# Moving y's normalisation to the end of a chunk's slots and turning y onto four PSUM banks at once

**Trace summary.** One profiled execution on the slowest core, in us unless ns is written; L12 is line 12 of the kernel. 1 busy time (PEld: TensorE's weight loads), 2 busy tenths in 40 slices (PEclk: granted clock), 3 DMA queues, 4 the chain that ended last, 5 costly groups with the idle time before them and its releaser, 6 DMA issues. The chain is left out here.

```text
span 2318.0 us, 30275 instructions
## 1 busy us (share of the span) xinstructions
PE 2045.3 (88%) x9152; PEld 1312.9 (57%) x9152; DVE 2134.0 (92%) x3024; ACT 1660.3 (72%) x2520; POOL 2002.0 (86%) x1641
## 2 busy tenths in 40 slices
PE   7669989899898989989898998989899898987968
PEld 4346565656555555655655656565555556555554
DVE  4999999999999999999999999999999999998950
ACT  5657777777777777787777777777777777776622
POOL 4777999989999998999989899998989999898944
PEclk8759999999999999999999999999999999998979
DMA  5111211211122121112211121111112111111201
GB/s 145 33 37 44 71 55 61 60 56 55 56 65 61 54 63 53 60 55 65 64 54 58 56 61 56 64 60 56 51 58 72 55 60 51 56 55 46 78 14 46
DMA packets 92994, 134.26 MB, mean 58 GB/s; under 512 B 12048, under 2 KB 43024, under 8 KB 92832
## 3 DMA queue, kind: packets, MB, share of 16 engines
q1 hardware_dynamic: 92832, 132.34, 18.3%
HBM read 123.13 MB, written 9.18 MB: 57 GB/s over the span
## 5 line engine op out<-in xcount | busy, mean ns | idle before, releaser
L868 DVE TENSOR_TENSOR_SCAN h<-d_a,carry,d_bu 128x512 f32<-128x512 f32 x1024 | 1259.4, 1267 | 53.5 <-ACT d_a L651 49.2
L1146 POOL TENSOR_TENSOR d_bu<-delta_u,b_rows 128x1024 f32<-128x1024 f32 x512 | 1202.5, 2359 | 4.2
L651 ACT ACTIVATE d_a<-delta,a_neg 128x512 f32<-128x512 f32 x1024 | 696.4, 689 | 440.1 <-DVE h L868 434.6
L474 PE MATMUL ht<-ident,h 128*128 128x128 f32 x4096 | 599.7, 290 | 115.4 <-DVE y_t L881 96.7
L474 PEld LDWEIGHTS ht<-ident,h 128*128 128x128 f32 x4096 | 491.9, 148 | 349.4 <-issue 111.4
L881 DVE SCALAR_TENSOR_TENSOR y_t<-ht,c_t,y_t 128x512 f32<-128x512 f32 x864 | 599.1, 735 | 0.5
L551 PE MATMUL ring<-x_t,w_gate_sb 128*128 128x512 f32 x640 | 313.0, 618 | 22.9 <-ACT delta L830 19.2
L580 PE MATMUL dn<-w_down_sb,up_hidden 128*128 128x256 f32 x1280 | 305.5, 381 | 15.8 <-POOL up_hidden L1211 10.8
L558 PE MATMUL ring<-x_t,w_up_sb 128*128 128x512 f32 x640 | 294.7, 603 | 14.3 <-ACT silu_gate L762 13.9
L1206 POOL TENSOR_TENSOR up_hidden<-silu_gate,up_hidden 128x512 f32<-128x512 f32 x160 | 204.2, 1276 | 100.3 <-issue 61.1
L580 PEld LDWEIGHTS dn<-w_down_sb,up_hidden 128*128 128x128 f32 x1280 | 234.6, 190 | 73.2 <-issue 32.5
(11 more groups left out here) (129 smaller groups left out, 2035.8 us busy)
## 6 DMA issues: line engine op xcount, KB each, us to landing
b_rows<-b_rows_hbm SPq DMA_DIRECT2D x256, 256.0 KB, 3.5
coef_rows<-coef_rows_hbm SPq DMA_DIRECT2D x128, 256.0 KB, 3.4
xa<-L_attn_x_in SPq DMA_DIRECT2D x16, 512.0 KB, 5.1
xr<-L_attn_x_in SPq DMA_DIRECT2D x16, 512.0 KB, 5.1
out<-xr SPq DMA_DIRECT2D x15, 512.0 KB, 2.9
w_in_sb<-L_attn_W_in_in SPq DMA_DIRECT2D x1, 1024.0 KB, 6.4
w_gate_sb<-L_ffn_experts_gate_in SPq DMA_DIRECT2D x2, 512.0 KB, 5.1
w_up_sb<-L_ffn_experts_up_in SPq DMA_DIRECT2D x2, 512.0 KB, 5.7
```

The lines of the kernel that those rows point to most:

```text
L474: last = nc.tensor.transpose(HT[q % HTS][:, j * P:(j + 1) * P], H[:, (NS * c + n) % HS, j, a * P:(a + 1) * P], IDN[:, :])
L651: nc.scalar.activation(DA[i % DAS][:, :], DL[:, r, j, :], ACT.Exp, scale=ANEG[:, j, n:n + 1]).then_inc(ex.sem, 1)
L868: nc.vector.tensor_tensor_scan(H[:, (NS * s + n) % HS, j, :], DA[(n * J + j) % DAS][:, :], BU[:, (2 * n + j // 2) % 4, j % 2, :], CARRY[:, ...
L1146: nc.gpsimd.tensor_tensor(BU[:, (2 * n + h) % 4, :, :], DU[:, 2 * h:2 * h + 2, :], BB[:, n % 2, :].unsqueeze(1).to_broadcast([P, 2, T]), A ...
```

**Timings so far.**

| what | value |
|---|---|
| time, median of 3 | 2319.56 us (2318.57 to 2322.51) |
| profiled execution: its time / its span | 2319.8 us / 2318.0 us |
| VectorE (DVE) busy | 2134.0 us, 92% |
| TensorE (PE) matmul busy | 2045.3 us, 88% |
| GpSimd (POOL) busy | 2002.0 us, 86% |
| ScalarE (ACT) busy | 1660.3 us, 72% |
| 1024 scans, busy | 1259.4 us, 1267 ns each |
| scans' idle time before them, released by `d_a` | 49.2 us |

**Reference program.**

```python
x = x + _layernorm(mamba(_layernorm(x)))
x = x + _layernorm(moe(_layernorm(x)))

# mamba: d_inner 512, 16 states
xz = x @ W_in;  x_in, z = split(xz)
u = silu(causal_conv4(x_in) + conv_b)
dt_lr, Bm, Cm = split(u @ W_xproj)
delta = softplus(dt_lr @ W_dt + b_dt)
dA = exp(delta * A);  dBu = delta * u * Bm
h_t = dA_t * h_{t-1} + dBu_t            # for each channel and state
y_t = sum_n h_t[n] * C_t[n]
out = ((y + D_skip * u) * silu(z)) @ W_out

# moe: 2 shared and 8 experts of width 128, coefficients of the best two
out = sum_e coef_e * (silu(x @ gate_e) * (x @ up_e)) @ down_e + shared
```

**Modification.** y's statistics move to slot 60, its factors to slot 60 of the same pass, the scaled copies to slot 62 of the same pass. The first two quarters of tokens of y are turned onto the `ring` banks in slot 63; the rest is turned between the last state's four quarters in slots 0 and 1, for all four banks, and the last state's quarters are added to all four banks one after the other. The D term's second half moves from slot 5 to slot 4.

```diff
-        YD_PE, YD_DVE, Y_GATE, OUT_PE = (1, 4), (3, 3, 5, 5), 4, (5, 5, 6, 6)
+        YD_DVE, Y_GATE, OUT_PE = (3, 3, 4, 4), 4, (5, 5, 6, 6)
-        Z_PE, Z_ACT, Y_STATS = (9, 9, 58, 60), (8, 8), 61
+        Z_PE, Z_ACT, Y_STATS, Y_NORM = (9, 9, 58, 60), (8, 8), 60, 62
@@ TensorE
-                    for q in LAST_Q.get(t, ()):
+                    for i, q in enumerate(LAST_Q.get(t, ())):
                         if ffn:
                             transpose_state(s - 1, q)
+                            if t == 0 and i == 1:
+                                transpose_y(s - 1, lo - 1, (0, 1), (2, 3))
+                            if t == 1:
+                                transpose_y(s - 1, lo - 1, (2, 3), (2 * i, 2 * i + 1))
+                    if ffn and t == 1:
+                        for a in range(NT):
+                            transpose_last(s - 1, a)
...
+                    if with_scan and t == SLOTS - 1:
+                        transpose_y(s, lo, (0, 1), (0, 1))
...
+            def transpose_y(c, lo, js, quarters):
                 for j in js:
+                    if quarters[0] == 0:
+                        if j < 2:
+                            pe.wait_ge(*ring_user_before(c + 1, lo + 1, "yd", j))
+                        else:
+                            pe.wait_ge(norm["y"].sem, norm["y"].at(c - 1))
+                            if exists(c + 1):
+                                pe.wait_ge(ct.sem, ct.at(c + 1))
+                    for a in quarters:
+                        pe.wait_ge(*added(c, SLOTS - 2 * NT + a))
+                        nc.tensor.matmul(yd_bank(j)[:, a * P:(a + 1) * P], YT[:, a, j * P:(j + 1) * P], IDN[:, :],
+                                         start=(a == 0), stop=False, is_transpose=True, skip_group_check=True)
+
+            def transpose_last(c, a):
+
+                pe.wait_ge(*added(c, SLOTS - NT + a))
+                for j in range(J):
                     step = nc.tensor.matmul(yd_bank(j)[:, a * P:(a + 1) * P], YB[:, a, j * P:(j + 1) * P], IDN[:, :],
                                             start=False, stop=(a == NT - 1), is_transpose=True,
                                             skip_group_check=True)
...
             def ffn_part(s, lo, t):
                 c = s - 1
-                for half in range(2):
-                    if t == YD_PE[half]:
-                        for j in (2 * half, 2 * half + 1):
-                            transpose_y(s, lo, j)
-                        for a in range(NT):
-                            transpose_last(s, a, (2 * half, 2 * half + 1))
@@ ScalarE
-                    if lo == CHUNKS and t == 0:
-                        normed_y(s - 2)
...
-                    if exists(lo - 2) and lo != CHUNKS and t == 2:
-                        normed_y(s - 2)
...
+                    if ffn and t == Y_NORM:
+                        normed_y(s - 1)
@@ GpSimd
-                    if exists(lo - 2) and t == 0:
-                        rstd_of("y", s - 2)
+                    if ffn and t == Y_STATS:
+                        rstd_of("y", s - 1)
```

More of the change, by code:

```diff
@@ L476, in transpose_state @@
                 last.then_inc(ht_full.sem, 1)
[L478 to L486, removed]
-                for a in range(NT):
[L488 to L493, removed]
-                for j in js:
+            def transpose_y(c, lo, js, quarters):
+                for j in js:
+                    if quarters[0] == 0:
[12 more added lines that the diff above has]
+                for j in range(J):
                     step = nc.tensor.matmul(yd_bank(j)[:, a * P:(a + 1) * P], YB[:, a, j * P:(j + 1) * P], IDN[:, :],
```

**Effect.** New time over old: 0.9957, so close to no change.

The kernel after took 2313.35 us (median, 2311.86 to 2314.47); the kernel before, timed on the same chips, took 2323.43 us (2318.57 to 2326.96). The ratio is 0.9957, with a 95% interval from 0.9947 to 0.9968: 0.43% faster. The profiled executions are 6.9 us apart (spans 2318.0 and 2311.1 us).

A forecast was written before the change was run, and what follows sets the result against it. VectorE was taken to bound the kernel: 2319.6 us, plus 4 over 14 boundaries (about +0.3 each), less 1.5 in the tail, gave 2322 us, range 2309 to 2331.

The forecast's parts named there:

- the sum per boundary: Per chunk boundary: 0.2 + 0.8 us new wait, less 0.81 won, perhaps 0.1 to 0.2 small waits: about +0.3 us.
- The new turn of y wins the wait before the D term's second half: VectorE, chunk boundary: slot 4 and turning all four banks at once win at most 0.81 us of idle time.
- The early copies and factors cost 1.0 us of scan waits: ScalarE, chunk boundary: copies (1.93 us) delay the decay factor, 0.2 us wait, then scan three, 0.8 us more.
- GpSimd's later product `d_bu` lies inside ScalarE's wait: GpSimd, chunk boundary: y's factors (about 1.8 us) move second d_bu's end from 995.65 to about 997.5, inside ScalarE's wait.
- The D terms' last quarter of y comes about 1.3 us later, without harm: Chunk boundary: the D terms' last quarter comes about 1.3 us later, but VectorE is later too.
- The tail saves 1.5 us: Tail: VectorE waits 6.29 us for the last y; transposes between the last states save about 1.5 us.
- The prediction's way to 2309 us: Copies fit ScalarE's waits, stalls stay 0.2 us; 0.6 us per boundary and 2 us of tail won; over 0.2% faster: 0.27.

**Why the prediction was wrong.**

The prediction started from 2319.6 us, the median of three runs, and forecast 2322 us, slightly slower. Measured were 2323.43 us before and 2313.35 us after, 10.1 us or 0.43% faster. Two steps failed. The price of the early copies and factors (y's scaled copies on ScalarE and its factors on GpSimd, moved to the end of a chunk), forecast at 1.0 us of scan waits per boundary between two chunks, was 0.62 us, so that the sum per boundary had the wrong sign; and waits that came from TensorE's clock, worth about 5.8 us, were not in the sum at all. The two account for the 10.1 us.

In what follows, scans are counted within a chunk and stretches run from start to start; the first stretch is scan 1 to scan 4. "The one-go turn" is the new turning of y onto all four PSUM banks in slots 63, 0 and 1. "The last state's turn" is TensorE's transposes of the last four quarters of h, which ScalarE then copies ahead of the decay factor for the third scan of the next chunk. A "spell" is a time in which TensorE was granted half its clock, 1.2 in place of 2.4 GHz.

**The clock: about 5.8 us, absent from the prediction.** In the kernel before, the granted clock fell at some boundaries, the last state was turned late, and the third scan of the next chunk waited 0.4 us for its decay factor. The profiled execution before had spells at 7 of 15 boundaries, and scan 1 to scan 4 took 4.02 to 4.06 us at six of them in place of 3.54 us. The kernel before with nothing but doubled transposes on TensorE near each boundary had 3.54 us everywhere and took 2317.67 us, against 2323.48 us for before beside it. The prediction was read from one boundary, at full clock, and took it for all (14 by its count; there are 15).

After the change these 0.5 us have no price of their own any more. Spells still come, at 12 boundaries, but at 11 of them they are 3.4 us long and over (988.1 to 991.5 us at one of them) about as TensorE begins to turn the last state (991.2 us). At the twelfth, the first of all, it lay over that turn, and scan 1 to scan 4 took 4.38 us. In the other 14 chunks this stretch took 4.13 to 4.25 us, with a spell or without, as its third scan now waits for what the early copies and factors hold up: at a boundary with a spell it went from 4.05 to 4.16 us, at one without from 3.54 to 4.16 us. In the kernel with the early copies and factors alone the last state was turned in a spell at all 15 boundaries (6.8 us long at 12), and the stretch stayed at 4.20 us in a typical chunk. So the new wait covers the old one in part; how much of the 5.8 us is this cover and how much the earlier end of the spells was not measured.

**The sum per boundary: +0.3 us forecast, -0.27 us measured at full clock, about -4 us in all.** With the clock's cost set aside, 2317.67 to 2313.35 us is -4.3 us, which agrees with 15 x (0.62 - 0.89) = -4.0.

- *The new turn of y wins the wait before the D term's second half:* right, and the main gain at every boundary. 0.81 us was forecast, 0.89 us is the difference of scan 4 to scan 7 (7.05 to 6.16 us). But the D term's earlier slot has no part in it: with the second half back in slot 5 the kernel took 2312.65 us.
- *The early copies and factors cost 1.0 us of scan waits:* right in kind, too large. Measured at full clock: 0.62 us (3.54 to 4.16 us from scan 1 to scan 4). This is the mis-sized term that turned the sum's sign. Durations were added end to end; in the trace after, a decay factor of 0.72 us starts at 992.00 and the next activation at 992.61, 0.61 us later. The scaled copies also started 1.43 us ahead of the chunk's first scan (990.20 and 991.63 us), where 1.18 us were assumed, so the second scan did not wait (0.2 us had been forecast). The Trainium skill (ScalarE: Activation LUTs, What ACT_TABLE_LOAD costs) says that back-to-back activations overlap by about 93 ns; the trace agrees, with 0.72 - 0.61 = 0.11 us here.
- *GpSimd's later product `d_bu` lies inside ScalarE's wait:* right, but without the margin. It ended at 994.48 us, with the decay factor (994.48 us) and not about 0.5 us ahead of it, as forecast. With GpSimd's factors short the first stretch stayed at 4.08 us, with half the copies left out at 4.15 us (one run each); with both it fell to 3.66 us and the kernel to 2306.53 us. So both late pieces set the wait, at once.
- *The D terms' last quarter of y comes about 1.3 us later, without harm:* right in effect. Counted from the chunk's first scan, the last transpose onto the first two banks ended 0.85 us later than before (996.87 - 991.63 = 5.24 against 999.01 - 994.62 = 4.39 us), and no D term waited for it at this boundary.
- *The tail saves 1.5 us:* the D term did come 1.3 us sooner after the start of the last scan (8.86 us before, 7.59 us after), but the output projection gave it back. Both views by windows, before and then after, over the projection up to its first statistics:

```profile
2231.80:2238.20 6.40, 6.40 (x30) 5.65 (x31) 0.12 (x1) 0.00 (x0) 2.47 (x3) 1.00 0.01 3
```

```profile
2223.70:2231.80 8.10, 8.10 (x30) 6.86 (x31) 0.10 (x1) 0.00 (x0) 2.94 (x3) 0.79 0.00 0
```

The same 30 matmuls took 6.4 us at full clock and 8.1 us at a mean clock of 0.79, and the statistics came 18.4 us after the last scan's start in both kernels. Last scan to end moved by 0.6 us in all.

The prediction's way to 2309 us came near the time by other steps than those that were measured: it had copies that fit into ScalarE's waits and stalls of 0.2 us, where the third scan waited 0.50 us and 0.27 us per boundary were won, not 0.6.

The main cause of the outcome is TensorE's work between the chunks: y turned onto all four banks in one go, inside TensorE's waits. The kernel before with only the early copies and factors took 2330.79 us, about 7 us more than the 2323.48 us before; with the one-go turn added it took 2312.65 us, 18.1 us less. In the profiled executions scan 4 to scan 7 became 20.2 us shorter by it, of which about 2 us were lost elsewhere: some 13 us are the D term's wait that the kernel before had too, at 15 boundaries, and 6.8 us are a second wait under the early copies alone, of 0.9 to 1.2 us in the six chunks whose spell ended latest. That the one-go turn itself shortens the spells was not isolated from the time at which it lets the rest run. That the clock made the waits before was: more work on TensorE alone took them away (2323.48 to 2317.67 us).

**What to carry to other kernels.**

A stretch that repeats 15 times should be read in all 15 before one of them is priced: here a 0.4 us wait stood at six boundaries and not at the one that was read, and its cause was a clock and not an order of work. A new wait can cover an old one at the same place, so prices of single waits don't simply add. Work put into TensorE's idle time ahead of a critical passage can pay twice, once by being out of the way and once by the clock: here transposes merely done a second time won 5.8 us. When two engines end a wait within 0.1 us of each other, shortening one shows next to nothing (0.08 and 0.01 us here, 0.50 us for both); take both.

**What the runs showed of the hardware.**

- The mean granted clock doesn't rank the kernels: 0.958 in the profiled execution before and 0.944 after, which is the faster. Where the spell falls decides. In the kernel before, one over the last state's turn, of 3.4 or 6.8 us, cost about 0.5 us (4.05 against 3.54 us) at six of seven boundaries; after the change, a spell of 3.4 us ahead of it left the stretch at 4.16 us, and the three chunks without a spell took 4.17 to 4.25 us.
- Within one kernel the clock goes with the time: the 14 executions of the kernel before that were timed beside the experiments took, for instance, 2326.04 us at a mean clock of 0.939, 2323.52 us at 0.949 and 2318.86 us at 0.955. The profiled one, 2319.8 us at 0.958, is at the quick end, so it probably shows fewer spells than most; the others were not traced.
- Equal work doesn't fix the clock: TensorE was busy for 7.90 of 10.40 us ahead of a boundary with a spell and of one without, in one execution.
- Transposes alone, done twice, went with a clock that stayed up: half-clock spells at 1 boundary of 15 in place of 7. The Trainium skill (TensorE: Matmul & The Clock Gate, Part 4: PE-mode transpose) says that a transpose doesn't count as busy time in the way of a matmul and the full clock doesn't engage for it. By that rule the doubled transposes would have changed nothing; the run took 5.8 us off, so here the measurement decides.
- The spread differs by kernel: the kernel before spread over 8.4 us (2318.57 to 2326.96), the one with doubled transposes over 2.2 us and the kernel after over 2.6 us.
